# First experts of a two-layer decoder: gate and up products made turned, from weight blocks copied a tile ahead

### Which function is being tuned?

```python
x = hidden_states.reshape(-1, h)
probs = jax.nn.softmax(x @ router_weight, axis=-1)
_, topk_idx = jax.lax.top_k(probs, K)                       # K = 2
routing_map = jax.nn.one_hot(topk_idx, E, dtype=probs.dtype).sum(axis=1)
local_probs = probs * routing_map
y = jnp.einsum('th,ehf->tef', x, w1)
y1, y2 = jnp.split(y, 2, axis=-1)                           # gate and up, 176 columns each
g = jax.nn.silu(y1) * y2
o = jnp.einsum('tef,efh->teh', g, w2)
out = jnp.einsum('teh,te->th', o, local_probs)
```

### What does the change do?

Gate and up are made turned. The stationary side is a block of 88 columns of the weights, the moving side is the turned rows, and the output has 88 partitions (inner columns) and 128 columns (tokens): two blocks for gate, two for up. A weight block at a computed address is not read by TensorE straight: VectorE copies the gate half and ScalarE the up half of the next tile's expert into `staged`, two tiles deep, and each of the two engines reads the column table into registers of its own. Silu and the product work on 88 x 256 in place of 128 x 176. The product is already turned, so the two transposes and ScalarE's copy of their result are gone, and the down product of a tile comes one step earlier. The table of down columns is shifted by one tile in place of two.

```diff
-        active = loop[:, 2 * P:2 * (P + F0)].rearrange("p (s n) -> p s n", s=2)
-        h = loop[:, 2 * (P + F0):2 * P + 4 * F0].rearrange("p (s n) -> p s n", s=2)
-        hT = loop[0:chunk, 1024:1024 + 2 * chunks * P].rearrange("p (s n) -> p s n", s=2)
+        active, hT = (loop[0:chunk, (a + 1) * 2 * P:(a + 1) * 2 * P + 2 * chunks * P].rearrange("p (s n) -> p s n", s=2)
+                      for a in (0, chunks))
+        staged = loop[:, 2 * P + 4 * chunks * P:2 * P + 4 * chunks * P + 4 * F0].rearrange("p (s a n) -> p s a n", s=2, a=2)
...
-            def gate_and_up(n, at):
+            def gate_and_up(n):
                 s = n % 2
                 pe.wait_ge(rowT_ready, n + 1)
                 wait_tiles(pe, h_ready, n - 1)
-                pe.matmul(bank[GATE[s]][:, 0:F0], rowT[:, s, :], ff["up"][:, bass.ds(at, F0)], start=True, stop=True).then_inc(gate_ready, 1)
-                pe.matmul(bank[UP[s]][:, 0:F0], rowT[:, s, :], ff["up"][:, bass.ds(at + F0, F0)], start=True, stop=True).then_inc(up_ready, 1)
-
-            def turn_h(n):
+                for a, (out, there, ready) in enumerate(((GATE[s], gate_staged, gate_ready), (UP[s], up_staged, up_ready))):
+                    pe.wait_ge(there, n + 1)
+                    for c in range(chunks):
+                        mm = pe.matmul(bank[out][0:chunk, part(c)], staged[:, s, a, part(c, chunk)], rowT[:, s, :],
+                                       start=True, stop=True)
+                    mm.then_inc(ready, 1)
+
+            def down(n, at):
                 pe.wait_ge(h_ready, n + 1)
-                wait_tiles(pe, hT_ready, n)
-                for c in range(chunks):
-                    mm = pe.transpose(bank[HT][0:chunk, part(c)], h[:, n % 2, part(c, chunk)], ident[:, :])
-                mm.then_inc(h_turned, 1)
-
-            def down(n, at):
-                pe.wait_ge(hT_ready, n + 1)
                 wait_tiles(pe, out_copied, n)
...
                 if is_tile(n):
-                    gate_and_up(n, pe.snap(columns[2 * s], min_val=0, max_val=(E - 1) * 2 * F0))
+                    gate_and_up(n)
                 if is_tile(n - 1):
-                    turn_h(n - 1)
-                if is_tile(n - 2):
-                    down(n - 2, pe.snap(columns[2 * s + 1], min_val=0, max_val=(E - 1) * chunks * D))
+                    down(n - 1, pe.snap(columns[2 * s + 1], min_val=0, max_val=(E - 1) * chunks * D))
...
-                act.activation(active[:, n % 2, :], bank[GATE[n % 2]][:, 0:F0], ACT.Silu).then_inc(gate_active, 1)
-
-            def copy_h(n):
-                act.wait_ge(h_turned, n + 1)
-                wait_tiles(act, out_ready, n - 1)
-                act.activation(hT[:, n % 2, :], bank[HT][0:chunk, 0:chunks * P], ACT.Copy).then_inc(hT_ready, 1)
+                act.activation(active[:, n % 2, :], bank[GATE[n % 2]][0:chunk, 0:chunks * P], ACT.Silu).then_inc(gate_active, 1)
+
+            columns = [act.alloc_register(f"first_up_column{c}") for c in range(2 * LANES)]
+
+            def stage_up(n):
+                if n % LANES == 0:
+                    act.reg_load(columns, column_at[0:1, bass.ds(2 * n, 2 * LANES)])
+                wait_tiles(act, up_ready, n - 1)
+                at = act.snap(columns[2 * (n % LANES)], min_val=0, max_val=(E - 1) * 2 * F0)
+                act.activation(staged[:, n % 2, 1, :], ff["up"][:, bass.ds(at + F0, F0)], ACT.Copy).then_inc(up_staged, 1)
 
             def step(n):
                 if is_tile(n + 1):
                     copy_row(n + 1)
+                    stage_up(n + 1)
                 if is_tile(n):
                     activate(n)
-                if is_tile(n - 1):
-                    copy_h(n - 1)
-
+
+            stage_up(0)
             copy_row(0)
...
+            columns = [vec.alloc_register(f"first_gate_column{c}") for c in range(2 * LANES)]
+
+            def stage_gate(n):
+                if n % LANES == 0:
+                    vec.reg_load(columns, column_at[0:1, bass.ds(2 * n, 2 * LANES)])
+                wait_tiles(vec, gate_ready, n - 1)
+                at = vec.snap(columns[2 * (n % LANES)], min_val=0, max_val=(E - 1) * 2 * F0)
+                vec.tensor_copy(staged[:, n % 2, 0, :], ff["up"][:, bass.ds(at, F0)]).then_inc(gate_staged, 1)
+
+            vec.wait_ge(tables_ready, 1)
+            stage_gate(0)
+
             def step(n):
                 s = n % 2
+                if is_tile(n + 1):
+                    stage_gate(n + 1)
                 if is_tile(n):
                     vec.wait_ge(gate_active, n + 1)
                     vec.wait_ge(up_ready, n + 1)
-                    wait_tiles(vec, h_turned, n - 1)
-                    vec.tensor_tensor(h[:, s, :], active[:, s, :], bank[UP[s]][:, 0:F0], ALU.mult).then_inc(h_ready, 1)
-                if is_tile(n - 2):
-                    lane = (n - 2) % LANES
-                    vec.wait_ge(out_ready, n - 1)
...
+                    wait_tiles(vec, out_ready, n - 1)
+                    vec.tensor_tensor(hT[:, s, :], active[:, s, :], bank[UP[s]][0:chunk, 0:chunks * P], ALU.mult).then_inc(h_ready, 1)
+                if is_tile(n - 1):
+                    lane = (n - 1) % LANES
+                    vec.wait_ge(out_ready, n)
...
```

More of the change, by code:

```diff
@@ L504, in retention_to_experts_layer @@
         rowT_ready = loop_sem("rowT_ready")
+        gate_staged = loop_sem("gate_staged")
+        up_staged = loop_sem("up_staged")
         gate_ready = loop_sem("gate_ready")
@@ L508, in retention_to_experts_layer @@
         h_ready = loop_sem("h_ready")
-        h_turned = loop_sem("h_turned")
-        hT_ready = loop_sem("hT_ready")
         out_ready = loop_sem("out_ready")
@@ L516, in retention_to_experts_layer @@
         last = PAIRS - 1
-        GATE, UP, HT, TURN, OUT = (0, 1), (2, 3), 4, 5, 6
+        GATE, UP, TURN, OUT = (0, 1), (2, 3), 5, 6
         VG = (7, 6, 7, 6)
@@ L1204, in lay_tables @@
                 for c, columns in enumerate((2 * F0, chunks * D)):
-                    steps.done(vec.tensor_scalar(steps_at[:, 2 * c:2 * c + SLOT_TILES, c], owner_f[:, :], float(E - 1),
+                    steps.done(vec.tensor_scalar(steps_at[:, c:c + SLOT_TILES, c], owner_f[:, :], float(E - 1),
                                                  float(columns), ALU.min, ALU.mult))
@@ L1328, in step @@
                     vec.wait_ge(up_ready, n + 1)
-                    wait_tiles(vec, h_turned, n - 1)
-                    vec.tensor_tensor(h[:, s, :], active[:, s, :], bank[UP[s]][:, 0:F0], ALU.mult).then_inc(h_ready, 1)
-                if is_tile(n - 2):
-                    lane = (n - 2) % LANES
-                    vec.wait_ge(out_ready, n - 1)
-                    if is_tile(n - 2 - LANES):
-                        vec.wait_ge(out_stored[lane], lane_count(n - 2 - LANES, lane))
+                    wait_tiles(vec, out_ready, n - 1)
[3 more added lines that the diff above has]
+                    vec.wait_ge(out_ready, n)
+                    if is_tile(n - 1 - LANES):
+                        vec.wait_ge(out_stored[lane], lane_count(n - 1 - LANES, lane))
                     vec.tensor_copy(y[:, lane, :], bank[OUT][:, 0:D]).then_inc(out_copied, 1)
```

### Where does the old version spend its time?

How to read it: one execution, slowest core, us unless ns; L and a number is a source line. 1 busy time by engine, 2 the same in 40 slices (tenths; PEclk the granted TensorE clock), 3 DMA queues, 4 the chain that set the end, 5 groups by cost and what they waited for, 6 DMA issues and landing times.

```text
span 684.9 us, 11182 instructions
## 1 busy us (share of the span) xinstructions
PE 536.6 (78%) x3380; PEld 392.9 (57%) x3380; DVE 404.1 (59%) x1300; ACT 284.1 (41%) x665; POOL 192.8 (28%) x187
## 2 busy tenths in 40 slices
PE   2598977657887998714888999898966799999970
PEld 1285663555655887613676667667643467666650
DVE  4457879798463433367648656959346455555545
ACT  2646665454241655421202246271720345555540
POOL 1102212725262555503122000214044032322330
PEclk9859999876888999956799599999986899999995
DMA  7910000404012222296000000000122111111107
GB/s 231 289 54 1 0 1 1 141 21 134 0 41 75 74 75 75 63 321 280 0 1 0 1 1 1 17 16 28 29 94 54 38 41 43 40 48 40 43 24 184
DMA packets 45053, 44.89 MB, mean 66 GB/s; under 512 B 8148, under 2 KB 40037, under 8 KB 44269
## 3 DMA queue, kind: packets, MB, share of 16 engines
q1 hardware_dynamic: 34917, 31.16, 15.4%
q0 software_dynamic: 4544, 9.35, 4.3%
q10 hardware_dynamic: 5536, 3.68, 1.9%
HBM read 31.79 MB, written 12.38 MB: 64 GB/s over the span
## 4 chain that ended last, share of the span: by engine, by line
PE 36%; DVE 13%; ACT 2%; issue 2%; DMA 2%; POOL 1%; SPq 0%; POOLq 0%; DVEq 0%; ACTq 0%
PE psum L1966 5%; PE psum L1980 5%; PE psum L1967 5%; PE psum L1793 3%; PE psum L1710 3%; PE psum L1973 3%; PE psum L1762 2%; DVE conv_idft L2154 2%; PE psum L1803 2%; DVE x L2428 1%; PE psum L1746 1%; PE psum L1832 1%; PE psum L1820 1%; DVE xat_rxT L2303 1%; PE psum L1720 1%
## 5 line engine op out<-in xcount | busy, mean ns | idle before, releaser
L2460 POOL DMA_INDIRECT slot_rows<-xat_xn_all,xat_slot_i x32 | 30.7, 961 | 130.8 <-DVE xat_slot_i L2224 122.2
L2466 POOL DMA_INDIRECT outputs<-xat_xn,kT x39 | 37.2, 954 | 97.2 <-DVE xat_xn L2418 97.2
L2039 ACT ACTIVATE arena<-psum 128x512 f32<-128x512 f32 x64 | 32.9, 611 | 58.8 <-PE psum L1793 58.6
L1411 POOL DMA_INDIRECT outputs<-first_o,arena x39 | 37.7, 967 | 40.0 <-DVE first_o L1336 40.0
L2407 DVE TENSOR_SCALAR arena<-psum 128x512 f32<-128x512 f32 x39 | 27.0, 692 | 30.5 <-PE psum L1966 30.5
L2116 ACT ACTIVATE arena<-arena 128x512 f32<-128x512 f32 x39 | 24.6, 630 | 45.3 <-DVE arena L2407 45.3
L2412 DVE TENSOR_TENSOR arena<-arena,psum 128x512 f32<-128x512 f32 x39 | 26.8, 687 | 27.3 <-ACT arena L2116 26.4
L1980 PE MATMUL psum<-ffn_down,arena 128*128 x312 | 41.4, 276 | 0.6 <-DVE xat_xn L2418 0.6
L2154 DVE TENSOR_REDUCE conv_idft<-psum 128x4 f32<-128x1024 f32 x32 | 37.4, 1209 | 7.5 <-PE psum L1762 7.1
L1966 PE MATMUL psum<-ffn_up,xat_qT 128*128 x78 | 40.9, 607 | 0.0
L1967 PE MATMUL psum<-ffn_up,xat_qT 128*128 x78 | 40.5, 601 | 0.0
(11 more groups left out here) (387 smaller groups left out, 1342.8 us busy)
## 6 DMA issues: line engine op xcount, KB each, us to landing
ffn_up<-in_ffn_up SPq DMA_DIRECT2D x1, 4096.0 KB, 16.0
arena<-slot_rows SPq DMA_DIRECT2D x39, 64.5 KB, 1.8
kT<-slot_rows SPq DMA_DIRECT2D x39, 64.5 KB, 1.8
kT<-in_ctx SPq DMA_DIRECT2D x1, 2048.0 KB, 9.1
arena<-in_ctxT SPq DMA_DIRECT2D x4, 512.0 KB, 6.4
arena<-outputs SPq DMA_DIRECT2D x8, 256.0 KB, 5.6
arena<-outputs ACTq DMA_DIRECT2D x8, 256.0 KB, 6.2
ffn_down<-in_ffn_down SPq DMA_DIRECT2D x1, 2048.0 KB, 19.7
```

The costliest lines, as they stand in the source:

```text
L1411: pool.indirect_dma_start(out=outputs_d, out_offset=bass.IndirectOffsetOnAxis(ap=row[:, n % ROW_LANES, D:D + 1].bitcast(U32), axis=0), in_ ...
L2039: act.activation(prob[:, s, hd, :, :], bank[RING[n % 4]].rearrange("p (a t) -> p a t", a=2), ACT.Exp, scale=XD ** -0.5).then_inc(probs_rea ...
L2466: pool.indirect_dma_start(out=outputs_d, out_offset=bass.IndirectOffsetOnAxis(ap=row[:, n % ROW_LANES, D:D + 1].bitcast(U32), axis=0), in_ ...
```

### How long did it take before?

| What | Value |
|---|---|
| median of three runs | 689.45 us |
| the profiled execution's own time | 686.76 us |
| its span | 684.9 us |
| mean granted TensorE clock | 0.868 |
| TensorE busy | 536.6 us (78%) |
| VectorE busy | 404.1 us (59%) |
| ScalarE busy | 284.1 us (41%) |
| GpSimd busy | 192.8 us (28%) |
| from 223 to 283 us: TensorE, VectorE, ScalarE, GpSimd busy | 55.59, 22.55, 34.34, 32.86 us |
| from 223 to 283 us: granted clock | 0.99 |

### Did it help?

The kernel now needs 0.61% less time.

The changed kernel takes 682.24 us in the median of 20 runs (678.63 to 689.5), against 687.89 us of the kernel before in 20 runs (680.69 to 693.72). The ratio is 0.9939, with a 95% interval from 0.991 to 0.9968: 4.2 us faster, between 2.2 and 6.2. The ratios here leave out slow runs, those more than 1.5% above the fastest of their kernel (three of the twenty before, one of the changed), so they can differ from those of the medians: here the medians of all runs lie 5.65 us apart. Both programs scatter by about 1% around their medians, which is more than the change.

What follows compares the result with a forecast made beforehand. TensorE's 1.46 us a tile was to bound the loop in place of row-buffer latency, mean 1.53: 36 x (1.71 - 1.53) = 6.5 us plus 1.4 of drain, 689.45 - 7.9 = about 682; forecast 682.5 us, range 678 to 690.

Steps and rivals of the forecast that it cites:

- The main cause: Loop over the first experts' 39 tiles: down product a step earlier frees row buffers sooner, their bound 1.71 to 1.38 us.
- The step of TensorE: First experts' loop: gate and up become eight passes, 0.90 us, the turns go; 1.38 becomes about 1.46 us a tile.
- The mean step: First experts' loop: 1.53 us a tile after 1.71, TensorE's 1.46 plus what is left of register loads and uneven DMA.
- The formula for the ring of buffers: Eight row buffers: 8 T = 3.9 T + R, R = 7.0 us at T = 1.71; with 2.9 T, T = 1.38.
- One step less: End of the first experts' loop: one step less of drain, about 1.4 us saved.
- The step that missed: Whole kernel time: 6.5 us from the loop's steps and about 1.4 of drain, 7.9 us off 689.45.
- The way to the other side: First experts' loop: row waits stay, register loads on ScalarE and VectorE hold TensorE up; 694 us; slower by over 0.5%: 0.12.

### Why was the prediction right, and which of its steps were not?

**The main cause, as forecast: the row buffers come free a step earlier.** A row is loaded into one of eight buffers only when the output of the tile eight before it is stored. The change makes the down product in the step after gate and up, not two steps after. In the loop over the 39 tiles the queue's waits for that store fell from 20.2 to 8.8 us (17.7 to 12.0 in a second trace of each), TensorE's waits for a row vanished once the loop was filled, and the 38 steps from the first down product to the last took 57.34 us in place of 62.96. With that one part undone (down product one step later, a third buffer for the turned product so that nothing else waits) the loop took 63.91 us and the time was that of the kernel before (ratio 1.0003, 0.995 to 1.0056). With 12 row buffers given to that same kernel, it took 57.50 us. And 12 row buffers in the kernel before, with nothing else altered, brought its loop to 57.03 us. Without the earlier release the change brought the loop nothing; with enough buffers it was not needed.

Two DMAs stand between the down product and the next row in a buffer: the scatter of the output, and the load of the row. Both from the kernel before, with the median us from issue to landing at the end of the line:

```profile
outputs<-first_o,arena POOLq DMA_INDIRECT x39, 2.3
arena<-slot_rows SPq DMA_DIRECT2D x39, 64.5 KB, 1.8
```

The Trainium skill, page "DMA: Bandwidth & Descriptors", section "Anatomy of one DMA — SWDGE (gpsimd) path", gives a DMA that GpSimd issues a fixed cost of about 2.0 us and a part for its bytes at 436 GB/s; for the 64 KB of the scatter that makes about 2.15 us, an estimate from the page, and the measured 2.3 us agree with it. The section lays most of the fixed cost to the receipt of the write at the target, which no run here shows.

**The step of TensorE: right.** Forecast were eight passes of 0.11 us, 0.90 in all, and a step of 1.46 us after 1.38; measured are 0.88 and 1.43. The Trainium skill, page "TensorE: Matmul & The Clock Gate", section "Back-to-back issue gap", gives about 81 ns for each matmul of 128 columns in a stream of weight loads and matmuls; by that the eight passes would take 0.65 us, an estimate from the page. These float32 passes take 110 ns, at a granted clock of 1.00, and the measurement decides.

**The mean step: right in size, 1.51 us for 1.53 forecast, but partly by luck.** The forecast gave the gain to the row buffers, and put 0.07 us a step on what would be left of register loads and uneven DMA. In the kernel before, the register load of every fourth step made that step up to 0.69 us longer, which alone is 0.17 us a step. The forecast named nothing that would make it smaller, and the change did: the load came down to 0.28 us, 0.07 a step. TensorE no longer computes the addresses of gate and up from registers just loaded, as it reads them from the fixed place of the copies. With gate and up read from a fixed column in the kernel before (the first expert's weights for every tile), and nothing else altered, such a step fell from 2.07 to 1.74 us. What this is worth in the loop depends on the row waits: 3.9 us with 8 row buffers, 1.5 us once there are 12. So of the 5.6 us that the loop gained, the row buffers made 5.9 and the addresses 1.5, counted in this order, and the longer plain steps took back 1.8. Counted the other way round, 3.9 are the addresses and 3.5 the row buffers; the run that undoes only the earlier release loses 6.6. The changed kernel's own loads into VectorE and ScalarE (0.60 and 0.55 us) left no more than those 0.28 us in a step with a load, and once 0.2 us of waiting for VectorE's copy; what part of the 0.28 is theirs was not tested.

**The formula for the ring of buffers was only roughly right.** It put eight steps equal to 3.9 steps plus 7.0 us for copy, scatter and reload, which gives 1.71 us a step for any kernel with the late down product and eight buffers. The 7.0 us came from a stretch of 35 tiles at 1.71 us; the 38 steps of the loop took 1.66. With the down product late and three buffers for its input the mean was 1.68, near it though that kernel's plain step is 0.05 us longer. With the fixed column it was 1.55. Row waits come in clumps, in a few steps of every eight, and a mean does not describe them. The same base of 1.71 makes the forecast gain in the steps, 6.5 us, larger than the measured 5.6.

**One step less: right in size, wrong in place.** Forecast was 1.4 us less of drain. From the last down product to the next stage's first work on x it takes 8.5 us in both kernels. The saving is at the fill: from the first turn of a row to the first down product it takes 6.2 and 5.4 us in two traces before, 4.4 and 4.5 after.

**The step that missed: how much of the loop's gain reaches the time.** Forecast were 7.9 us off. The stretch from the first turn to the next stage is in fact 6.1 to 7.4 us shorter in two traces of each kernel. But the time fell by 4.2 us (2.2 to 6.2) in 20 runs of each, and by 1.6 us (2.3 more to either side) in a second session. The forecast of 682.5 us lies beside the measured 682.24 partly by luck: the kernel before, taken at 689.45 us from three runs, has a median of 687.89 in twenty. Part of the difference may be chance. The stages behind the loop, the same instructions in all, took 389.4 to 396.5 us in ten traces, and the time went with the granted clock there, from 0.88 down to 0.85, whatever the kernel. With 12 row buffers in the kernel before the loop's distance fell by 5.9 us, and the time by 0.5 us, at most 3.4. So a traced gain of 6 us came out smaller in the time more than once. Whether a shorter loop itself lowers the clock behind it, no run decides: the five traces with a loop below 58 us have 393.8 us behind it on average, the five with a longer one 392.3, and either group spreads by 6 us.

**The way to the other side did not come.** It needed row waits that stay and side engines that hold TensorE up; ScalarE has 1.00 us of work a tile and VectorE 0.95, under TensorE's 1.43.

### What carries over to other kernels?

Count the steps from the filling of a buffer to its release, DMAs included: taking a stage out of a pipeline may pay through the buffers it frees, even when it adds work to the busiest engine. Then test it from the other side, with more buffers, before rewriting the stage: 12 in place of 8 gave the same loop here (57.03 us, where the change gave 57.34), at the cost of a constant. And look at the step behind a register load by itself. Here matmuls that took their address from it started 0.3 to 0.4 us later than usual, beside 0.3 us by which the turn before them, which reads a fixed place, was late.

### What did the runs show that I had not expected?

- A register load of 0.60 us makes a step of TensorE up to 0.69 us longer when matmuls with computed addresses follow it (0.57 in the run with 12 row buffers), about 0.37 when only the down product's do, and 0.28 when the gate and up products read copies at fixed places.
- Putting the down product a step later with two buffers for its input cost more than the whole change had brought: VectorE's product waited 31.2 us for the down products, and the median of four runs was 695.52 us.
- Two traces of the same program differ by 6.0 us in stages of equal instructions, at a granted clock of 0.88 and 0.85 there. Among the 20 runs of the changed kernel, each 0.01 less of the mean granted clock goes with about 3.4 us more of span (a line fitted through them; correlation -0.76). A change of half a per cent in this kernel is seen in a trace of its stage, and in the time only over many runs.
